# Keys of the fourth attention, values of the third and a column transform, done in portions beside an expert FFN

## The diff under test

K of attention 6 (projection, squares, roots, normalization, transposes, split in high and low halves), the values of attention 4 and the column transform of w2 leave their places and become small steps (beside_3) behind the units 0 to 26 of the expert stage, in banks 2 and 3 of PSUM, which that half of the stage does not use. Values of attention 4 get their bias on VectorE as they leave PSUM, where GpSimd added it before. The bank pair of K is handled as 2 tiles of 256 columns per instruction. Values of attention 6 are copied by ScalarE where VectorE did it, and the query projection stands ahead of them. K's masks are put beside the second half of FFN 5, one mask per unit on VectorE and one on ScalarE. The key and value cleaning gets another spread over the units, the expansions of K and V move 3 and 5 units back, and several buffers change places.

```diff
@@ -66,6 +66,9 @@
 CLEAN = 5
 KEY_PIECES = KC * TOK // HALF
 PIECES = KEY_PIECES + B * (D // 2) // HALF
+STEPS = [2] * 3 + [1] * 24 + [2] * 6
+
+
...
@@ -248,10 +251,17 @@
 
 
         Kq = kpair[:, :].bitcast(F16).rearrange("p (i c b m s) -> p i c b m s", i=2, c=KC, b=B, m=4)
-        k16 = probs[:, 1, :].bitcast(F16).rearrange("p (i c n) -> p i c n", i=2, c=KC)
+        cflat = ctx[:, :, :].rearrange("p t n -> p (t n)")
+        k16 = cflat.bitcast(F16).rearrange("p (i c n) -> p i c n", i=2, c=KC)
+
+
+        k6 = early[:, 0:2048].rearrange("p (m n) -> p m n", m=4)
+        k6sq = cflat[:, 0:1024].rearrange("p (a n) -> p a n", a=2)
+        k6ss, k6ssv = (late[:, n * NT * 32:(n + 1) * NT * 32] for n in range(2))
+        k6rr = ssr[:, :, :].rearrange("p t n -> p (t n)")
         q16 = qT[:, :, :].rearrange("p c n -> p (c n)").bitcast(F16).rearrange("p (i c n) -> p i c n", i=2, c=KC)
         Vp = vpair[:, 0:B * 272].rearrange("p (b j h e) -> p b j h e", b=B, j=8, h=2)
-        Vc = ctx[:, :, :].rearrange("p t n -> p (t n)")
+        Vc = kpair[:, 6144:8192]
         Vq = vpair[:, 0:B * 288].rearrange("p (b j h e) -> p b j h e", b=B, j=16, h=2)
 
...
@@ -316,15 +326,12 @@
                 return wring[:, n % 2, W2COLS:W1COLS]
             return L("w2f")[:, (n % C2) * D:(n % C2 + 1) * D]
 
-        def mask_keys(half, multiply, done):
-
-            bs = slice(half * 8, half * 8 + 8)
-            for h in range(4):
-                for i in range(2):
-                    ins = multiply(Kq[:, i, :, bs, h, :],
-                                   k16[:, i, :, half * HALF:(half + 1) * HALF].rearrange("p c (b s) -> p c b s", s=S),
-                                   E("quad")[:, h:h + 1])
-            ins.then_inc(done, 1)
+        def mask_key(half, n, multiply):
+
+            bs, h, i = slice(half * 8, half * 8 + 8), n // 2, n % 2
+            return multiply(Kq[:, i, :, bs, h, :],
+                            k16[:, i, :, half * HALF:(half + 1) * HALF].rearrange("p c (b s) -> p c b s", s=S),
+                            E("quad")[:, h:h + 1])
 
 
         @block.sync
...
@@ -550,9 +549,8 @@
                 if n + 2 < FF[3] + FF[5]:
                     up_lo(n + 2)
                 if l == 3 and n < C1:
-                    if n < 6:
-                        for k in range(3 * n, 3 * n + 3):
-                            value_bias(k)
+                    if n in (8, 9):
+                        value_ones(n - 8)
                 elif l == 3:
                     attention_4(0, n - C1)
...
@@ -622,7 +619,7 @@
                         xT_ready(l, t + 1)
                     if t >= 4:
                         pe.wait_ge(a["raw"], first + t - 3)
-                    elif first:
+                    elif first and a is A[0]:
                         pe.wait_ge(a["v_done"], B - 3 + t)
                     if t == 4 and a is A[0]:
                         pe.wait_ge(s_early, 32)
...
@@ -829,19 +828,11 @@
 
             projection_T(kc(L("wk2")), ctxT, 0, 4)
             projection_T(kc(L("wk2")), ctxT, 1, 6)
-            pe.wait_ge(a["kq_done"], 4)
-            values(a, L("wv2"))
-            pe.wait_ge(a["v_done"], B)
-            pe.wait_ge(w2_bf, 6)
-            for n in range(4):
-
-                mm(ps[:, 4 + n, :], L("had"), w2h[:, n * 512:(n + 1) * 512]).then_inc(w2_mm, 1)
             pe.wait_ge(f3["gates"], 1)
             for t in range(NT):
                 ins = pe.transpose(ps[0:EP1, 1 + t // 4, (t % 4) * P:(t % 4 + 1) * P],
                                    ld[:, 0:NT * EP1].rearrange("p (t e) -> p t e", t=NT)[:, t, :], ident)
             ins.then_inc(f3["gT_full"], 1)
-
             f5 = Fs[5]
 
             def gate_up(o, c, g, half):
@@ -943,6 +934,7 @@
                         pe.wait_ge(a["p_ready"], t + 1)
                         if t == 0:
                             pe.wait_ge(a["v_ready"], 8)
+                            pe.wait_ge(a["v_bias"], 2)
                         PT = P4[:, t % 2, :].rearrange("p (j c n) -> p j c n", j=4, c=KC)
                         pv(a, t, 2 * h, lambda n, b: PT[:, n % 4, n // 4, b * S:(b + 1) * S], Vp, 8, 34)
                     elif part == 2:
...
@@ -954,17 +946,73 @@
                         pe.wait_ge(A[0]["o_read"], NT + 4 * h + 4)
                     layernorm_T_pair(5, 2 * h + s - 24)
 
+            a6 = A[6]
+
+            def transform_columns(n):
+                pe.wait_ge(w2_bf, 6)
+                if n:
+                    pe.wait_ge(w2_ev, 2 * n)
+                for i in range(2):
+                    mm(ps[:, 2 + i, :], L("had"), w2h[:, (2 * n + i) * 512:(2 * n + i + 1) * 512]).then_inc(w2_mm, 1)
+
+            def values_4(g):
+                bank = 2 + g % 2
+                if g < 2:
+                    pe.wait_ge(w2_ev, 3 + g)
+                else:
+                    pe.wait_ge(a["v_done"], g - 1)
+                for b in range(4 * g, 4 * g + 4):
+                    for k in range(KC):
+                        for h in range(2):
+                            ins = mm(ps[h * S:(h + 1) * S, bank, (b % 4) * P:(b % 4 + 1) * P], ctxT[:, k, b * S:(b + 1) * S],
+                                     kc(L("wv2"))[:, k, h * P:(h + 1) * P], k == 0, k == KC - 1)
+                ins.then_inc(a["v_full"], 1)
+
+            def keys_6(m):
+                if m < 2:
+                    pe.wait_ge(a["v_done"], 3 + m)
+                else:
+                    pe.wait_ge(a6["sq"], 2 * m - 2)
+                for t in (2 * m, 2 * m + 1):
+                    for k in range(KC):
+                        ins = mm(ps[:, 2 + m % 2, (t % 2) * D:(t % 2 + 1) * D], ctxT[:, k, tok(t)], kc(L("wk3"))[:, k, :],
+                                 k == 0, k == KC - 1)
+                ins.then_inc(a6["pr_full"], 2)
+
+            def keys_6_T(m):
+                pe.wait_ge(a6["normed"], 2 * m + 2)
+                if m >= 2:
+                    pe.wait_ge(a6["T_done"], 2 * m - 2)
+                for t in range(2):
+                    for c in range(KC):
+                        ins = pe.transpose(ps[:, 2 + m % 2, t * D + c * P:t * D + (c + 1) * P],
+                                           k6[:, m, t * D + c * P:t * D + (c + 1) * P], ident)
+                ins.then_inc(a6["T_full"], 2)
+
+            def beside_3(n):
+                if n < 2:
+                    transform_columns(n)
+                elif n < 6:
+                    values_4(n - 2)
+                elif n < 10:
+                    keys_6(n - 6)
+                elif n in (18, 20, 22, 24):
+                    keys_6_T((n - 18) // 2)
+
             pe.wait_ge(f3["x_lo"], 4)
-            pe.wait_ge(w2_ev, 4)
-            pe.wait_ge(f3["gT_ready"], 1)
+            pe.wait_ge(a["kq_done"], 2)
             up_3(0)
+            pe.wait_ge(a["kq_done"], 4)
             for n in range(FF[3]):
                 if n + 1 < FF[3]:
                     up_3(n + 1)
                 else:
                     gate_5(0)
                     linear_5(0)
+                if n == C1:
+                    pe.wait_ge(a6["T_done"], NT)
                 down_T(3, n)
+                beside_3(n)
                 if n >= C1:
                     attention_4(0, n - C1)
             for n in range(C2):
@@ -990,11 +1038,9 @@
             back_to_tokens(5, 1)
 
             a = A[6]
-            project(a, ctxT, L("wk3"), 0, 6)
-            values(a, L("wv3"))
             layernorm_T(6)
             project(a, xT, L("wq3"), NT, 6)
-            transpose_normed(a, k_tok, 0)
+            values(a, L("wv3"))
             transpose_normed(a, q_tok, NT)
             pe.wait_ge(a["masked"], 1)
             pe.wait_ge(a["T_done"], 2 * NT)
...
@@ -1281,15 +1317,44 @@
             act.wait_ge(f["x_lo"], 4)
             for half in range(2):
                 projection_out(2 * half, half, 4 + 2 * half, L("bqk2")[:, KC:2 * KC], xT)
-            for b in range(B):
-                act.wait_ge(a["v_full"], b + 1)
-                copy(Vc[:, b * (D // 2):(b + 1) * (D // 2)], ps[:, 4 + b % 4, 0:D // 2]).then_inc(a["v_done"], 1)
-            for n in range(4):
-                act.wait_ge(w2_mm, n + 1)
-                nc.scalar.activation(L("w2f")[:, n * 512:(n + 1) * 512], ps[:, 4 + n, :], ACT.Copy,
-                                     scale=1.0 / 32).then_inc(w2_ev, 1)
             act.wait_ge(f["gT_full"], 1)
             copy(gF[:, :].rearrange("p (a n) -> p a n", a=2), ps[0:EP1, 1:3, :]).then_inc(f["gT_ready"], 1)
+
+            a6 = A[6]
+
+            def transform_out(n):
+                for k in (2 * n, 2 * n + 1):
+                    act.wait_ge(w2_mm, k + 1)
+                    nc.scalar.activation(L("w2f")[:, k * 512:(k + 1) * 512], ps[:, 2 + k % 2, :], ACT.Copy,
+                                         scale=1.0 / 32).then_inc(w2_ev, 1)
+
+            def keys_6_out(m):
+                act.wait_ge(a6["pr_full"], 2 * m + 2)
+                copy(k6[:, m, :], ps[:, 2 + m % 2, :]).then_inc(a6["raw"], 2)
```

(178 more changed lines are left out.)

1 line of the change is left out of this document (removed).

## The program it belongs to

```python
x = x + tanh(g_ffn[1]) * L1_ffn(layernorm(x))      # experts: sum_e silu(x Wg_e) * (x Wu_e) @ Wd_e * cw_e, and a shared expert
x = x + tanh(g_xattn[2]) * L2_xattn(layernorm(x), ctx, mask)
#   k = clean(ctx @ Wk.T + bk); v = clean(ctx @ Wv.T + bv); 16 heads
x = x + tanh(g_ffn[2]) * L2_ffn(layernorm(x))
#   hidden = fwht(silu(x @ W1.T) * (x @ W3.T)); out = hidden @ W2.T
x = x + tanh(g_xattn[3]) * L3_xattn(layernorm(x), ctx)
#   q = rmsnorm(x @ Wq.T), k = rmsnorm(ctx @ Wk.T) by head (32 heads of 8), v = ctx @ Wv.T; softmax(q k) v
x = x + tanh(g_ffn[3]) * L3_ffn(layernorm(x))
```

## Where the time went without the edit

| | before |
|---|---|
| measured, median of 3 (us) | 869.86 (869.3 to 870.44) |
| the profiled execution (us) | 865.57, span 863.7 |
| TensorE busy (us) | 740.2 (86%) |
| VectorE busy | 576.8 (67%) |
| ScalarE busy | 411.9 (48%) |
| GpSimd busy | 314.9 (36%) |
| chain that ended last | TensorE 56%, VectorE 25%, ScalarE 8%, GpSimd 6% |

### Profiler output for the unedited kernel

One profiled execution on the slowest core, in us unless ns is written; L12 is line 12 of the kernel. 1 busy time (PEld: TensorE's weight loads), 2 busy tenths in 40 slices (PEclk: granted clock), 3 DMA queues, 4 the chain that ended last, 5 costly groups with the idle time before them and its releaser, 6 DMA issues.

```text
span 863.7 us, 14787 instructions
## 1 busy us (share of the span) xinstructions
PE 740.2 (86%) x5352; PEld 577.2 (67%) x5352; DVE 576.8 (67%) x1173; ACT 411.9 (48%) x786; POOL 314.9 (36%) x399
## 2 busy tenths in 40 slices
PE   4988669569889999998999998848885599999997
PEld 3766535456667888777777766637674498668885
DVE  4869531664488778685777856763488444669996
ACT  2453211125444565754555444623424742559995
POOL 5101340233496555562444552353432011103331
PEclk9969759778999999998999999968997555999999
DMA  9600000000335455432333310001100000067883
GB/s 357 219 2 2 1 0 1 1 0 20 102 121 153 154 154 170 143 129 91 113 118 121 117 49 25 25 25 33 41 2 0 3 4 2 0 201 215 238 244 106
DMA packets 33661, 75.66 MB, mean 88 GB/s; under 512 B 4388, under 2 KB 5564, under 8 KB 33084
## 3 DMA queue, kind: packets, MB, share of 16 engines
q1 hardware_dynamic: 33452, 73.74, 26.9%
q0 software_dynamic: 144, 1.05, 0.4%
HBM read 73.49 MB, written 1.28 MB: 87 GB/s over the span
## 4 chain that ended last, share of the span: by engine, by line
PE 56%; DVE 25%; ACT 8%; POOL 6%; issue 4%; DMA 2%; DVEq 0%; POOLq 0%; ACTq 0%
PE ps L593 52%; DVE xn L1454 2%; DVE x L1532 2%; ACT probs_r L1111 2%; POOL ctx L480 2%; DVE st L1535 2%; DVE hid_h L1755 1%; DVE hid_h_r L1636 1%; DVE probs L1567 1%; POOL probs_r L457 1%; DVE mid_t L1749 1%; DVE early L1809 1%; DVE mx L1566 1%; ACT kpair L1371 1%; PE ps L610 1%
## 5 line engine op out<-in xcount | busy, mean ns | idle before, releaser
L593 PE MATMUL ps<-qT_r,probs_r 128*128 128x512 f32 x768 | 229.4, 402 | 8.0 <-POOL probs_r L457 5.3
L593 PEld LDWEIGHTS ps<-qT_r,probs_r 128*128 128x128 f32 x768 | 143.9, 191 | 41.3 <-POOL probs_r L457 7.5
L593 PE MATMUL ps<-probs_r 128*128 128x512 f32 x288 | 107.3, 413 | 11.7 <-DVE hid_h_r L1636 11.3
L457 POOL TENSOR_TENSOR probs_r<-wring,probs_r 128x512 fp32r<-128x512 f32 x72 | 99.5, 1382 | 45.0 <-ACT probs_r L1111 44.2
L1111 ACT ACTIVATE probs_r<-wring 128x256 fp32r<-128x256 f32 (+1 forms) x160 | 80.3, 505 | 50.3 <-PE ps L593 43.2
L593 PE MATMUL ps<-xn_r,probs_r 128*128 128x512 f32 x288 | 90.9, 397 | 0.0
L435 POOL TENSOR_SCALAR ve<-mv 128x1 f32<-128x1 f32 x64 | 15.9, 248 | 200.1 <-DVE mv L1536 195.8
L1636 DVE TENSOR_TENSOR hid_h_r<-hid_h,probs_r 128x512 fp32r<-128x512 f32 x72 | 57.7, 802 | 41.9 <-ACT probs_r L1111 41.7
L464 POOL TENSOR_TENSOR probs_r<-wring,probs_r 128x256 fp32r<-128x256 f32 x56 | 47.0, 839 | 84.4 <-ACT probs_r L1111 83.9
L593 PEld LDWEIGHTS ps<-probs_r 128*128 128x128 f32 x288 | 55.9, 194 | 30.3 <-DVE hid_h_r L1636 18.2
L1210 ACT ACTIVATE act_s<-ps 128x512 f32<-128x512 f32 x72 | 43.1, 598 | 60.1 <-PE ps L593 59.5
(11 more groups left out here) (265 smaller groups left out, 1368.1 us busy)
## 6 DMA issues: line engine op xcount, KB each, us to landing
wring<-w_dram SPq DMA_DIRECT2D x56, 384.0 KB, 3.1
wring<-w_dram SPq DMA_DIRECT2D x32, 256.0 KB, 2.6
early<-gates_rows SPq DMA_DIRECT2D x32, 256.0 KB, 4.5
late<-gates_rows SPq DMA_DIRECT2D x32, 256.0 KB, 4.8
kpair<-gates_rows SPq DMA_DIRECT2D x28, 256.0 KB, 3.4
late<-late_dram SPq DMA_DIRECT2D x1, 5243.0 KB, 26.8
kpair<-gates_rows SPq DMA_DIRECT2D x8, 224.0 KB, 3.5
kpair<-gates_rows SPq DMA_DIRECT2D x8, 192.0 KB, 3.3
```

Source lines behind the costliest of these rows:

```text
L457: pool.tensor_tensor(WL[:, n % 2, 0:W2COLS], wring[:, n % 2, 0:W2COLS], WH[:, n % 2, 0:W2COLS], ALU.subtract).then_inc(Fs[l]["up_lo"], 1)
L593: return pe.matmul(o, lhsT, rhs, start=start, stop=stop, skip_group_check=True)
```

## Measured

The kernel now needs 0.59% less time.

The kernel after takes 864.77 us (median of seven, 858.88 to 867.56) against 869.86: ratio 0.9941, interval 0.9914 to 0.9969, or 5 us less where 21 were forecast. The profiled execution took 862.46 us, its span is 860.7 (before: 865.57 and 863.7).

What follows compares the result with a forecast made beforehand. The prediction took TensorE as the expert stage's limit (122.0 busy of 127 us) and a VectorE and GpSimd chain behind the FFN. Sum: 869.9 + 5 (stage, net of the front) - 23 (end) - 3 (clock) = 849 us, range 838 to 857.

Steps and rivals of the forecast that it cites:

- earlier start of the stage: Before the expert stage: first up product at about 207 us instead of 220.25, gates' round trip ending 12 to 13 us earlier; -13.
- GpSimd relieved: First units of the expert stage: GpSimd's bias additions, about 1 us each, go to VectorE; gives about 2 us.
- moved TensorE work: Expert stage: TensorE pays values 7.3, column transform 3.7, K's projection 7.1 and its transposes 2.0, together 20 us.
- of it hidden in idle gaps: Expert stage: 3 of the 20 us moved onto TensorE were let fall into its idle gaps.
- waits for the other engines, units 0 to 28: Expert stage: 3 us added for VectorE's root steps and for in-order waits.
- last unit to first scores: Behind the FFN: queries projected right behind the layernorm, first scores from 679.4 to about 656 us; -23 us.
- clock, first scores to the end: The shorter pause may keep the granted clock high, worth up to 15 us; expected to fall again, 3 us counted.
- strongest way to the other side: TensorE stands about 1 us in each of 28 first units, masks make ScalarE the limit: 875 us; slower overall 0.03.

## Afterwards

### Why the prediction was wrong

The kernel became 5 us faster (864.77 us for 869.86), and 849 us was forecast. What the change takes away was judged nearly right; what it puts into the expert stage was judged too cheap, and the clock behind it went the other way.

**Main cause of the measured outcome.** The change takes 34.5 us from two places and puts 26.4 into units 0 to 36 of the expert stage, most of it into units where TensorE had no idle time. From K's projection to the first up product the kernel takes 10.66 us instead of 24.17, and from the last FFN unit to the first scores 38.58 instead of 59.54. Units 0 to 28 grow from 125.2 to 146.9 us and units 28 to 36 from 39.0 to 43.7. Runs that undo or leave out a part show what this consists of:
- Values and column transform: with both ahead of the stage again, units 0 to 8 are 12.3 us shorter and the way to the first up product is 13.0 longer. That half of the move is nearly neutral (864.90 us in all).
- The key work: with none of it beside the stage, units 0 to 28 are 13.8 us shorter (850.16 us in all). With TensorE's matmuls and transposes alone they are 4.8 us shorter, so 9.0 us are TensorE's own time and 4.8 come with the other engines' steps.
- Units 28 to 36: 3.4 of their 4.7 us are cleaning steps that now lie there; they go when the cleaning is left out (858.31 us in all, a median of two). In the kernel before, leaving them out changed neither these units (38.98 for 39.00 us) nor the total (ratio 0.9997). In the kernel after the units ahead of 36 show the gain and the total doesn't: from K's projection to the end the profile without cleaning takes 662.1 us for 661.9, with 3.6 us more in units 36 to 71 at a granted clock of 0.90 for 0.92. The other 1.3 stays unexplained by a run; the expansions of V have moved into these units.
- Against this, the bias additions taken from GpSimd give back about 4 us in units 0 to 8. That is worked out: with values ahead those units take 40.44 us, less 1.9 of key work, where they took 42.81.

The terms of the forecast beside what the profiles show, in us:

| term | forecast | measured |
|---|---|---|
| earlier start of the stage | -13 | -13.5 |
| GpSimd relieved | -2 | about -4.3 |
| moved TensorE work | +20 | +21.3 |
| of it hidden in idle gaps | -3 | 0 |
| waits for the other engines, units 0 to 28 | +3 | +4.8 |
| units 28 to 36 | none | +4.7 |
| units 36 to 71 | none | +0.8 |
| last unit to first scores | -23 | -21.0 |
| clock, first scores to the end | -3 | +1.6 |
| sum | -21 | -5.6 |

**The start** was forecast at 12 to 13 us earlier; it is 13.5. This step holds.

**20 us of moved work on TensorE, of which 3 fall into idle gaps.** The 20 nearly hold, 12.3 and 9.0 in the runs. The gaps failed. The profile before had the number: TensorE was busy for 122.0 of 127 us, but 4.7 of the 5 idle us lay in units 4 to 7, and from unit 8 to 28 it was busy for 82.3 of 82.3 us. An average over a long window lent idle time to units that had none. And the gaps of units 3 to 7 were waits for weights that GpSimd splits behind its bias additions, 5.3 us in five waits. The change takes the additions away, which the forecast counted once more as the relief of GpSimd. The two terms are largely one idle time counted twice: 5 us together in the forecast, about 4 in the profiles.

**"3 us for VectorE's root steps and for in-order waits."** This was mis-sized: it measured 4.8 us in units 0 to 28. It isn't VectorE's total load: with the cleaning left out, units 12 to 28 kept 4.4 us over the run with TensorE's part alone. In the timeline of the kernel after it is single steps in a unit's path: one Sqrt with a table load of 1.28 us on either side of it, a reciprocal of 1.74 us on VectorE, and two-input operations that hold while GpSimd works. TensorE's gaps lie in the units right behind these steps; which of them costs how much was not tried. The strongest way to the other side, an in-order wait of 1 us in every unit, exists at a sixth of that size.

**Nothing was put down for units 28 to 36.** This is the largest term that the sum left out, 4.7 us. It has nothing to do with the keys: with all key work left out these units still took 43.63 us. 3.4 us of it are load on VectorE: these units and the third attention's steps beside them, with up to two cleaning steps each where there were none. Putting these steps back into units 0 to 26 moved the cost (3.5 us less in units 28 to 36, 3.7 more in 12 to 28) and left the time as it was (862.12 us, ratio to the kernel before 0.9940 where it was 0.9941). The cleaning was free in the kernel before; in the kernel after its last ten steps cost about 3.5 us, beside the keys' units as well as behind them.

**The table loads.** The Trainium skill, "ScalarE: Activation LUTs", section "What ACT_TABLE_LOAD costs", gives about 1283 ns for a load and about 1380 ns more for a drain. The trace agrees with the first, 1.28 us. It shows no drain ahead of or behind either load: in the kernel after the copy ahead ends at 293.93, the first load starts at 293.95, the Sqrt at 295.24, the second load at 295.68 and the SiLU at 296.97. The measurement decides: the switch there and back cost 3.0 us with the Sqrt itself.

**The end of the FFN.** First scores were to come 23 us sooner after the FFN and come 21.0 sooner. ScalarE's copies of the values, 0.3 us each, pace TensorE there as expected. The Sqrt between them brings a table load of 1.28 us, which the forecast left out. The masks beside the second half of the FFN were counted as free, and the strongest way to the other side had them make ScalarE the limit. Units 58 to 71 are 1.6 us longer, but they take 106.9 and 109.5 us in the two kernels without masks beside them and 106.9 to 110.8 in the six with masks. So no cost of the masks is shown.

**The clock.** 3 us were counted for the chance that it stays high in attention 6. It didn't, and this step is as far off as the units left out: granted clock 0.50, the lower of the two levels, from the first scores on for the next 55 us, in which TensorE was busy for 52. Before, the low level reached less far behind the first scores (0.53 over 50.6 us). From first scores to the end the kernel takes 185.8 us for 184.3, and 185.5 to 186.8 in the five other kernels with earlier first scores; the kernel before without cleaning, with the old end, takes 184.1. So 1.5 us or more of the shorter pause was given back, where 3 were to be won; that the clock is the reason is likely from these rows and wasn't tried by a run of its own.

The sum of the stretches, -13.5 +9.9 +5.2 +2.4 +4.2 +4.7 -0.8 +1.6 -21.0 +1.6, is -5.7 us from K's projection to the end, beside a median that fell by 5.1. That the two lie so close is partly luck, for the median also holds the start of K's projection, which moves by microseconds from profile to profile.

### What to carry to other kernels

Work moved beside a stage is hidden only if the limiting engine has gaps in the very units that receive it. Cut the stretch at its units and read each: here 96% over 127 us was 100% over 20 units and less only in the first few. Ask of each gap what makes it, for a gap that another part of the same change closes can't be counted again. Price a moved chain by its longest single steps on the helper engines as well as by their busy time, for a table load or a long reciprocal in a unit's path stops the limiting engine even where that helper, as ScalarE here, is busy for only 13 of 23 us. And look at what was free in the stage before, as the cleaning here: it may cost once new work lies beside it. Work that must run on the limiting engine anyway gains only where it comes from a place in which it kept everything waiting.

### What the runs showed of the hardware

A two-input VectorE operation from SBUF took 0.69 or 1.80 us, the same instruction on the same shape, and the long ones began while a GpSimd operation ran. In the timeline of the kernel after:

```profile
315.02 0.69 DVE L1851 TENSOR_TENSOR early<-early,ssr 128x512 f32<-128x512 f32 x1
...
318.83 1.80 DVE L1851 TENSOR_TENSOR early<-early,ssr 128x512 f32<-128x512 f32 x1
```

GpSimd's operations around them in the same kernel:

```profile
315.04 1.83 POOL L464 TENSOR_TENSOR probs_r<-wring,probs_r 128x512 fp32r<-128x512 f32 x1 [1.87 <-ACT probs_r L1157]
...
318.75 1.33 POOL L464 TENSOR_TENSOR probs_r<-wring,probs_r 128x512 fp32r<-128x512 f32 x1 [0.39 <-ACT probs_r L1157]
```

Who starts first keeps its length and the other is longer by somewhat less than the rest of it: GpSimd began 0.02 us behind VectorE, with 0.67 us of VectorE's operation to come, and took 1.83 instead of 1.33 us; VectorE began 0.08 us behind GpSimd, with 1.25 us to come, ended 0.55 us after it, and took 1.80 instead of 0.69. The other two of this line's four operations began 1.24 to 1.25 us before the end of a GpSimd operation too and took 1.79 us each. The Trainium skill, "Trainium Architecture — The Big Picture", section "What this means for kernel authors", calls the port pair that VectorE and GpSimd share an exclusive lock and not a split of bandwidth. This trace agrees, in that the first keeps its length. Every new two-input step on VectorE beside a stage in which GpSimd splits weights can thus cost nearly a GpSimd operation more than its own time.
